# Top-2 of 8 experts: every expert in every turn, or only the chosen pair in sorted blocks behind the last turn

### Which function is being tuned?

```python
# x (64, 128, 128) f32, ctx (64, 120, 128) f32, mask (64, 1, 128, 120)
x = x + cross_attention_one_head(layernorm(x), ctx)          # keys and values from ctx
x = x + self_attention_16_heads(layernorm(x))                # projections mixed of 4 experts, per batch
x = x + masked_cross_attention_16_heads(layernorm(x), ctx, mask)
h = layernorm(x)
# F = 256, E = 8, K = 2, on all 8192 rows of h
logits = h @ router_w.T
top, idx = top_k(logits, 2); probs = softmax(top)
combine = zeros(T, 8).at[arange(T)[:, None], idx].add(probs)
hmid = gelu(einsum('th,efh->etf', h, w1) + b1[:, None, :])   # every expert
y = einsum('etf,ehf->eth', hmid, w2) + b2[:, None, :]
x = x + einsum('eth,te->th', y, combine)                     # six of eight weights are 0
```

### What was edited?

The expert loop leaves the turn. In a turn, GpSimd now marks for each row its pair of experts among 64 cells (28 can occur), TensorE counts with triangular and all-ones matrices how many earlier rows have the same pair, and GpSimd scatters each row (normalised row, residual with b2 added, two weights, row number: 260 floats) to its pair's region in DRAM. Behind the last turn, a table of blocks is computed; the end of each region is filled up with empty rows; and 60 blocks (a constant: (8192 + 28 x 255) // 256 + 1) of 256 rows run one after the other, each with the weights of its two experts loaded from DRAM by register. The results are scattered to the output by row number. The weights of all experts are no longer held in SBUF.

The pieces stand in this order: SyncE behind the last turn, GpSimd in the turn (`pairs` at step j = 4 of the back phase, `places` at 10, `scatter` at 13) and behind the last turn, ScalarE (`turned(i)`, then `gelu(i - 1)`), VectorE in the turn and in block i, TensorE.

```diff
-    STEPS = SLOTS + HN + 3
+    STEPS = SLOTS + 16
+    BLOCKS = (B * TOK + PAIRS * (BLK - 1)) // BLK + 1
+        rw = [sb(f"rw{i}", [P, 2, WIDE]) for i in range(3)]
+        we = [[sb(f"we{i}{k}", [P, HID + FC * P + FC]) for k in range(2)] for i in range(3)]
...
+            sp.dma_start(block_at(DUMMY), empty[:]).then_inc(filled, 16)
+            sp.wait_ge(fin_s, 4)
+            for e in range(E1):
+                for f in range(e):
+                    row = sp.value_load(fill_at[0:1, e * E1 + f:e * E1 + f + 1], min_val=0, max_val=DUMMY - BLK)
+                    sp.dma_start(block_at(row), empty[:]).then_inc(filled, 16)
+            sp.wait_ge(filled, 16 * (PAIRS + 1))
+            sp.wait_ge(sc_d, 16 * GROUP * NG)
+            sp.wait_ge(fin_s, 11)
+            for i in range(BLOCKS):
+                row, high, low = (sp.value_load(tab_i[0:1, k, i:i + 1], min_val=0, max_val=most)
+                                  for k, most in enumerate((DUMMY, E1 - 1, E1 - 1)))
+                if i >= 3:
+                    sp.wait_ge(by_p, 2 * (i - 2))
+                    sp.wait_ge(by_s, i - 2)
+                sp.dma_start(rw[i % 3][:], block_at(row)).then_inc(row_in[i % 3], 16)
+                for k, e in enumerate((high, low)):
+                    sp.dma_start(we[i % 3][k][:], d["experts"][bass.ds(e, 1), :, :]
+                                 .rearrange("o p c -> p (o c)")).then_inc(we_in[i % 3], 16)
...
+            def pairs(d_):
...
+                nc.gpsimd.tensor_tensor(both[:], high, low, ALU.mult).then_inc(rt, 1)
+                gp.wait_ge(rt, at(d_, "rt", 2))
+                nc.gpsimd.tensor_tensor(oh[:], both[:], tri[:].rearrange("p (o e) f -> p o e f", o=1)
+                                        .broadcast_to([P, GROUP, E1, E1]), ALU.mult).then_inc(rt, 1)
+                for b in range(GROUP):
+                    gp.wait_ge(rt, at(d_, "rt", 3 + b))
+                    nc.gpsimd.tensor_tensor(seen[:, b + 1, :], seen[:, b, :],
+                                            oh[:, b].rearrange("p e f -> p (e f)"), ALU.add).then_inc(rt, 1)
...
+            def scatter(d_):
+                gp.wait_ge(red_s, at(d_, "red_s", 2))
...
+                for b in range(GROUP):
+                    nc.gpsimd.indirect_dma_start(
+                        sorted_rows[:, :], bass.IndirectOffsetOnAxis(ap=dest[:, b:b + 1], axis=0),
+                        RW[:, b, :], None, bounds_check=DUMMY - 1, oob_is_err=False).then_inc(sc_d, 16)
...
+            for i in range(BLOCKS):
+                gp.wait_ge(by_s, i + 1)
+                gp.wait_ge(at_out, i + 1)
+                for t in range(2):
+                    nc.gpsimd.indirect_dma_start(
+                        d["out"].rearrange("b t c -> (b t) c"),
+                        bass.IndirectOffsetOnAxis(ap=where[i % 3][:, t:t + 1], axis=0),
+                        res[i % 3][:, t, :], None, bounds_check=OUT_ROWS - 1,
+                        oob_is_err=False).then_inc(out_d[i % 3], 16)
...
-                    if d_ is not None and 1 <= j < HN + 1:
-                        gelu(t, d_, j - 1)
...
+            def turned(i):
+                act.wait_ge(bx_p, i + 1)
+                act.wait_ge(bh_p, 2 * (i - 1)) if i >= 2 else None
+                nc.scalar.activation(xt[i % 2][:], x_bank[i % 2][:, 0:2 * P], ACT.Copy).then_inc(bx_s, 1)
+
+            def gelu(i):
+                act.wait_ge(by_p, 2 * (i - 1)) if i >= 2 else None
+                act.wait_ge(we_in[i % 3], 32 * (i // 3 + 1))
+                for k in range(2):
+                    act.wait_ge(bh_p, 2 * i + k + 1)
+                    for f in range(FC):
+                        nc.scalar.activation(hid[i % 2][k][:, f, :], h_bank[k][:, f * 2 * P:(f + 1) * 2 * P], ACT.Gelu,
...
-                    if d_ is not None and j >= 4 and j % 2 == 0:
-                        accumulate(t, d_, (j - 4) // 2)
+                    if d_ is not None and j == 12:
+                        dve.wait_ge(rt, at(d_, "rt", 10))
+                        nc.vector.tensor_reduce(red[:], prod[:], AX_X, ALU.add).then_inc(red_s, 1)
+                        dve.wait_ge(red_s, at(d_, "red_s", 1))
+                        nc.vector.tensor_copy(dest[:], red[:, 2, :]).then_inc(red_s, 1)
...
+                dve.wait_ge(row_in[i % 3], 16 * (i // 3 + 1))
+                dve.wait_ge(out_d[i % 3], 32 * (i // 3)) if i >= 3 else None
+                nc.vector.tensor_copy(where[i % 3][:], src[:, :, 2 * P + 2]).then_inc(at_out, 1)
+                dve.wait_ge(by_p, 2 * i + 2)
+                for t in range(2):
+                    last = nc.vector.scalar_tensor_tensor(out=tmp[i % 2][:, t, :], in0=y[:, 0, t, :],
+                                                          scalar=src[:, t, 2 * P:2 * P + 1], in1=src[:, t, P:2 * P],
+                                                          op0=ALU.mult, op1=ALU.add)
+                last.then_inc(by_t, 1)
+                dve.wait_ge(by_t, i + 1)
+                for t in range(2):
+                    last = nc.vector.scalar_tensor_tensor(out=out[:, t, :], in0=y[:, 1, t, :],
+                                                          scalar=src[:, t, 2 * P + 1:2 * P + 2], in1=tmp[i % 2][:, t, :],
+                                                          op0=ALU.mult, op1=ALU.add)
+                last.then_inc(by_s, 1)
...
+            def positions(d_):
+                pe.wait_ge(rt, at(d_, "rt", 7))
+                pe.wait_ge(tk[1], at(d_, "tk1", 1))
                 for b in range(GROUP):
-                    for f in range(FC):
...
+                    mm(psA[:, b * CELLS:(b + 1) * CELLS], pre[:], oh[:, b].rearrange("p e f -> p (e f)"), stop=False)
+                    last = mm(psA[:, b * CELLS:(b + 1) * CELLS], ones[:], seen[:, b, :], start=False)
+                last.then_inc(pos_p, 1)
...
+            def turn(i):
+                pe.wait_ge(row_in[i % 3], 16 * (i // 3 + 1))
+                pe.wait_ge(bx_s, i - 1) if i >= 2 else None
+                for t in range(2):
+                    last = nc.tensor.transpose(x_bank[i % 2][:, t * P:(t + 1) * P], rw[i % 3][:, t, 0:P], ident[:])
+                last.then_inc(bx_p, 1)
+
+            def hidden(i):
+                pe.wait_ge(we_in[i % 3], 32 * (i // 3 + 1))
+                pe.wait_ge(bx_s, i + 1)
+                for k in range(2):
+                    pe.wait_ge(bh_s, 2 * FC * (i - 1) + FC * (k + 1)) if i >= 1 else None
+                    for f in range(FC):
+                        last = mm(h_bank[k][:, f * 2 * P:(f + 1) * 2 * P], we[i % 3][k][:, f * P:(f + 1) * P],
+                                  xt[i % 2][:])
+                    last.then_inc(bh_p, 1)
+
+            def outputs(i):
+                if i >= 2:
+                    pe.wait_ge(by_s, i - 1)
...
+                    pe.wait_ge(bh_s, 2 * FC * i + FC * (k + 1))
+                    for t in range(2):
+                        for f in range(FC):
+                            last = mm(y_bank[i % 2][:, (2 * k + t) * P:(2 * k + t + 1) * P],
+                                      hid[i % 2][k][:, f, t * P:(t + 1) * P],
+                                      we[i % 3][k][:, HID + f * P:HID + (f + 1) * P], start=f == 0, stop=f == FC - 1)
+                    last.then_inc(by_p, 1)
+
+            for i in range(BLOCKS + 2):
+                if i < BLOCKS:
+                    turn(i)
+                if 1 <= i < BLOCKS + 1:
+                    hidden(i - 1)
+                if i >= 2:
+                    outputs(i - 2)
```

More of the change, by code:

```diff
@@ L56 @@
 UNITS = 2 * GROUP
-AHEAD = 4
+BLK = 256
+WIDE = 260
 PARTS = (0, 32, 64, 96)
@@ L100, in build @@
     FC = HID // P
-    HN = E1 * FC
-    STEPS = SLOTS + HN + 3
+    STEPS = SLOTS + 16
+    CELLS = E1 * E1
+    PAIRS = E1 * (E1 - 1) // 2
+    CAP = B * TOK + BLK
+    DUMMY = PAIRS * CAP
+    BLOCKS = (B * TOK + PAIRS * (BLK - 1)) // BLK + 1
+    OUT_ROWS = B * TOK
+    sorted_rows = nc.dram_tensor("sorted_rows", (DUMMY + BLK, WIDE), F32).ap()
     NG = B // GROUP
@@ L223, in build @@
         attT = sb("attT", [P, P])
-        hid = [sb(f"hid{i}", [P, GROUP * P]) for i in range(AHEAD)]
+        RW = sb("RW", [P, GROUP, WIDE])
+        chosen = sb("chosen", [P, GROUP, E1])
+        both = sb("both", [P, GROUP, E1, E1])
+        oh = sb("oh", [P, GROUP, E1, E1], BF16)
+        seen = sb("seen", [P, GROUP + 1, CELLS], BF16)
+        posb = sb("posb", [P, GROUP, CELLS])
+        prod = sb("prod", [P, 3, GROUP, CELLS])
+        red = sb("red", [P, 3, GROUP])
+        dest = sb("dest", [P, GROUP], U32)
+        idrow = sb("idrow", [P, GROUP])
+        step512 = sb("step512", [P, GROUP])
+        rows_done = sb("rows_done", [P, 1])
+        empty = sb("empty", [P, 2, WIDE])
+        cnt_i = sb("cnt_i", [CELLS, 1], I32)
+        nb_i = sb("nb_i", [CELLS, 1], I32)
+        nbc = sb("nbc", [CELLS, 1])
+        nbb = sb("nbb", [CELLS, P])
+        fill_at = sb("fill_at", [1, CELLS], I32)
+        nbr = sb("nbr", [P, CELLS])
```

(156 more changed lines are left out.)

114 lines of the change are left out of this document (53 added, 61 removed).

### What does the profiler show before the change?

How to read it: one execution, slowest core, us unless ns; L and a number is a source line. 1 busy time by engine, 2 the same in 40 slices (tenths; PEclk the granted TensorE clock), 3 DMA queues, 4 the chain that set the end, 5 groups by cost and what they waited for, 6 DMA issues and landing times.

```text
span 2029.3 us, 38772 instructions
## 1 busy us (share of the span) xinstructions
PE 1734.2 (85%) x12692; PEld 1133.5 (56%) x12692; DVE 1376.1 (68%) x4003; ACT 1224.0 (60%) x2898; POOL 242.1 (12%) x416
## 2 busy tenths in 40 slices
PE   3579898897988989898898989889898988979987
PEld 1345565555555655555565556556555655655655
DVE  1477758576785867768586776858678586866653
ACT  1366567574765747576575656657575675746653
POOL 2020101101010110101111010111101011010100
PEclk9778999888999999999998999989899999988988
DMA  3000000000000000000000000000000000000000
GB/s 103 9 12 6 6 11 7 15 5 5 10 5 15 5 5 16 5 10 5 15 5 5 16 5 10 5 15 5 5 16 5 10 5 11 1 6 6 1 6 6
DMA packets 36462, 21.40 MB, mean 11 GB/s; under 512 B 10976, under 2 KB 35712, under 8 KB 36096
## 3 DMA queue, kind: packets, MB, share of 16 engines
q1 hardware_dynamic: 36352, 20.24, 3.6%
HBM read 16.04 MB, written 4.19 MB: 10 GB/s over the span
## 4 chain that ended last, share of the span: by engine, by line
PE 62%; DVE 24%; issue 7%; ACT 6%; SPq 0%; DVEq 0%; DMA 0%; POOL 0%; ACTq 0%; POOLq 0%
PE psS L976 27%; PE psA L976 11%; PE psT L1150 9%; DVE nm L843 5%; PE psO L976 5%; PE psX L976 4%; DVE wc L965 4%; PE psT L976 2%; DVE X L901 2%; PE psX L1184 1%; ACT pr L580 1%; DVE nm L847 1%; DVE sd L855 1%; ACT L636 1%; PE psX L1012 1%
## 5 line engine op out<-in xcount | busy, mean ns | idle before, releaser
L843 DVE TENSOR_REDUCE nm<-psS 128x4 f32<-128x480 f32 (+1 forms) x512 | 341.7, 667 | 167.2 <-PE psS L976 166.1
L564 ACT ACTIVATE pt<-psT 128x1024 f32<-128x1024 f32 (+1 forms) x256 | 263.2, 1028 | 199.6 <-PE psT L1150 197.5
L976 PE MATMUL psS<-km,qg 32*128 32x480 f32 (+1 forms) x1024 | 298.6, 660 | 27.3 <-DVE sd L855 27.3
L636 ACT ACTIVATE hid<-psS,mo_b 128x512 f32<-128x512 f32 x256 | 178.8, 699 | 205.9 <-PE psS L976 204.3
L580 ACT ACTIVATE pr<-psS,nm 128x120 f32<-128x120 f32 (+1 forms) x1024 | 289.0, 375 | 7.3 <-DVE nm L847 6.8
L1150 PE MATMUL psT<-ident,pr 128*120 128x128 f32 (+1 forms) x2048 | 288.4, 287 | 0.0
L976 PE MATMUL psS<-XD,mo_w 128*128 128x512 f32 x512 | 278.4, 644 | 2.4 <-ACT hid L636 1.8
L1150 PEld LDWEIGHTS psT<-ident,pr 128*120 128x120 f32 (+1 forms) x2048 | 245.9, 147 | 43.7 <-ACT pr L580 22.7
L573 ACT ACTIVATE pr<-sd 128x512 f32<-128x512 f32 (+1 forms) x256 | 158.1, 617 | 109.3 <-DVE sd L855 109.3
L855 DVE TENSOR_TENSOR sd<-psS,nm 128x512 f32<-128x512 f32 (+1 forms) x256 | 172.7, 675 | 24.8
L901 DVE SCALAR_TENSOR_TENSOR X<-psS,wgt,X 128x128 f32<-128x128 f32 x256 | 71.8, 343 | 156.4 <-PE psS L976 156.4
(11 more groups left out here) (156 smaller groups left out, 2423.6 us busy)
## 6 DMA issues: line engine op xcount, KB each, us to landing
X<-in_x SPq DMA_DIRECT2D x16, 256.0 KB, 2.8
out_x<-X SPq DMA_DIRECT2D x16, 256.0 KB, 2.3
ctx_in<-in_ctx SPq DMA_DIRECT2D x16, 240.0 KB, 3.1
msk_in<-in_mask SPq DMA_DIRECT2D x16, 240.0 KB, 2.7
mo_w<-in_mo_w SPq DMA_DIRECT2D x2, 1024.0 KB
ff_w<-in_ff_w SPq DMA_DIRECT2D x1, 768.0 KB
xa_w<-in_xa_w SPq DMA_DIRECT2D x1, 256.0 KB
xb_w<-in_xb_w SPq DMA_DIRECT2D x1, 256.0 KB
```

What stands on the lines that cost most here:

```text
L564: nc.scalar.activation(pt[i % 2][0:nk], psT[0:nk].rearrange("p a (h t) -> p (a h) t", t=P), ACT.Copy).then_inc(pt_s, 1)
L636: nc.scalar.activation(hid[n % AHEAD][:], h_bank[n % 2][:], ACT.Gelu, bias=mo_b1[:, n // FC, n % FC:n % FC + 1]).then_inc(h_s, 1)
L843: nc.vector.tensor_reduce(m, src, AX_X, ALU.max, negate=True).then_inc(nm_s, 1)
L976: return nc.tensor.matmul(out, lhsT, rhs, start=start, stop=stop, **kw)
```

### How fast was the old version?

| | us |
|---|---|
| median of 3 runs (lowest, highest) | 2023.54 (2021.26, 2032.02) |
| the profiled execution, its span | 2032.24, 2029.3 |
| TensorE busy | 1734.2 (85%) |
| VectorE busy | 1376.1 (68%) |
| ScalarE busy | 1224.0 (60%) |
| GpSimd busy | 242.1 (12%) |
| the chain that ended last: TensorE, VectorE, ScalarE | 62%, 24%, 6% |
| Gelu on ScalarE, 256 of 128x512 | 178.8 |
| experts' sums on VectorE, 512 of 128x128 | 71.8 + 72.0 |
| one turn (transposes of ctx_in at 1000.39 and at 1119.73) | 119.34 |

### What was expected?

The prediction took the blocks to be bound by waiting for row fetches and the back phase by VectorE and a serial routing chain: 2023.5 - 235 (turns) + 45 (table, fills, first block) + 590 (blocks) = 2424, predicted 2420 us, range 2260 to 2550.

### Faster or slower?

The kernel now needs 21.8% more time.

The changed kernel takes 2465.35 us (median of 4 runs, 2462.79 to 2470.5) against 2022.92 us of the kernel before (4 runs): 1.218 times as long, 95% interval 1.2156 to 1.2209. The prediction was 2420 us, in a range of 2260 to 2550.

A forecast was written before the change was run, and what follows sets the result against it.

The forecast's parts named there:

- the ring: Blocks: block i's row fetch waits for block i-3's outputs and sums, so a block takes near 10 us, not TensorE's 4.2.
- about 1 us of hand-overs: Blocks: part of the near 10 us per block, beside 1.5 us sums, 2.8 us fetch and 4.3 us TensorE.
- perhaps a lower granted clock: Blocks: a possible slower TensorE clock, named within the near 10 us per block without a size of its own.
- the experts' 31 us of TensorE: Back phase of a turn: eight experts over four batches take about 31 us of TensorE, which the change removes.
- only 14 us shorter: Turns: back phase falls from 51 to some 37 us, held by VectorE and a serial routing chain; 235 us in all.
- table, fills and the first block: Behind the last turn, overlapping nothing: fills of 7.5 MB about 30 us, table chain and first block 15 us more.
- the blocks at 590 us: Behind the turns: 60 blocks, run whatever the routing, at near 10 us each.
- The other side: Blocks at TensorE's 4.2 us (252 us), turns 20 us shorter (320 in all), ending at 2000 us; faster by over 0.5%: 0.04.

### Why was the prediction right: a ring of one fetch, and little to win in the turn?

**The main cause.** The changed kernel takes 2465 us instead of 2023 us because the experts left a place where they cost 18 us a turn and came to one where nothing else runs, and where each of 60 blocks waits in a ring: its rows are fetched only when the work before it is done. In the profiled executions the turns became 210 us shorter (about 201 us against the median of the kernel before); behind them came 35 us of table and fills and 610 us of blocks. Of the 610 us, the ring is the larger part: with a fourth buffer for rows and weights alone the kernel took 2126 us, 339 us less, and the blocks 263 us.

**The ring.** I had said that a block takes near 10 us though TensorE needs 4.2 us, because the rows of block i are fetched when the sums of block i-3 are done, and TensorE stands in order: those outputs last, then the transposes of block i, with nothing between. That was right. The block in the timeline of the change is 10.6 us: 1.5 us from the last output to the next fetch, 2.8 us to its landing, 6.3 us of TensorE. When the weights' loads were left out of all but three blocks, a third of the reading remained and the time didn't change (2467.8 us), so the weights' bytes are not what a block waits for. With one buffer more, which lets the fetch start a block earlier, the transposes hardly wait and a block takes 4.4 us. The Trainium skill, "DMA: Bandwidth & Descriptors", section "Anatomy of one DMA — SWDGE (gpsimd) path", fits about 2.0 us plus bytes at 436 GB/s for a transfer, an estimate of 2.6 us for these 266,240 bytes; the rows' fetches, though issued by SyncE, landed after 2.6 us in the median, so this trace agrees.

**The clock.** Beside 1.5 us of sums, 2.8 us of fetch and 4.3 us of TensorE I had set about 1 us of hand-overs and "perhaps a lower granted clock". It came out otherwise: in the block of the timeline 1.5, 2.8 and 6.3 us are all of the 10.6 us, so hand-overs beyond the 1.5 us are nothing and the clock costs 2 us. That the block was near right has some luck in it, since the hand-overs made room for the clock. The granted clock was 0.73 of full over the blocks, and the hidden products of a block took 3.62 us, where they take 1.89 us with the same shapes when TensorE doesn't wait before them. That is the 1.2 GHz level against 2.4 GHz: in this block the granted clock was 0.50 from the transposes to the end of the hidden products, behind 4.3 us of idle TensorE, and 1.00 in the last 1.3 us of the outputs. With the wait filled by 16 products without use per block, the clock in the blocks was 1.00 and the kernel took 2357 us, 109 us less for more work. So of the 339 us that the fourth buffer gave back some 109 us are the clock and the rest is the wait itself. The Trainium skill, "TensorE: Matmul & The Clock Gate", section "Part 1: The HAM clock gate", says that the clock follows how busy the engine has been recently; the run with the filled wait agrees.

**The turns.** I had said that without the experts' 31 us of TensorE a turn becomes only 14 us shorter, since the back phase is then held by a chain of VectorE and GpSimd work, the routing in it; 235 us in all. It became 11.9 us shorter, 210 us in all (about 201 against the median), so this is the term that was sized wrong, by 25 to 34 us.

The 14 us were given in one sum, without a price for the routing by itself. The runs give both parts: the kernel before with all experts left out took 1730 us, 18.3 us a turn less than before, and the routing gives back 6.4 us of that. Of the 6.4 us 3.0 went when the scatters were moved two steps back (2423 us, 42 us less). In the change, four scatters of about 1.28 us each stand on GpSimd before the reciprocal deviation of the next group, on which VectorE and then TensorE wait, and TensorE idles 10.5 us there; with the scatters behind it 4.4 us. Up to 0.9 us of the gain can be not the waiting but VectorE's normalisation, which the move took away from an addition on GpSimd. The place of the other 3.4 us is open.

That the experts cost 18 us a turn and not 31 I had put down to the chain alone. That was not shown: without the experts the remaining products on TensorE took 1369 us instead of 1196, at a granted clock of 0.83 instead of 0.93, so part of what their removal could have given may have gone to the clock, and no run says how much.

**What ran behind the turns.** I had priced table, fills and the first block at 45 us and the blocks at 590 us, 635 us in all; they took 645 us. The 28 fills alone took 31 us, for 7.5 MB. The number of blocks is a constant, as I had said: the queue of the output's scatters moved 0.22 MB in the 20 us from 2300 us on and 0.00 MB in the 20 us from 2340 us on, while the blocks kept their 10 us. In the same trace 14 pairs of these scatters start from 2341 us on, and they move next to nothing. So about 14 of the 60 blocks hold empty rows alone, nearly 120 us of the span. A number of blocks read from the table might have saved them with these inputs; that was not tried. The software queue in these two stretches of the change (packets, MB, share of 16 engines), one in each block of text:

```profile
q0 software_dynamic: 128, 0.22, 2.9%
```

```profile
q0 software_dynamic: 128, 0.00, 0.5%
```

**The other side.** I had said that the time could end at 2000 us if blocks ran at TensorE's 4.2 us and each turn became 20 us shorter. The first half came true with a fourth buffer: about 4.4 us a block (263 us for 60). The second did not: even with neither experts nor routing a turn became only 18.3 us shorter. Hence the kernel with the ring opened is still slower than before, 2126 against 2021 us: its 263 us of blocks and 35 us of table and fills stand alone, and TensorE's part of them, 237 us, is what the two chosen experts and the empty rows cost, with nothing under it. In the kernel before, all eight experts stood beside work of VectorE and GpSimd and cost 291 us.

### What carries over to other kernels?

Before work is cut out of a pipelined loop, ask what the loop would cost without it (here 291 us less, where TensorE spent some 500 us on it), and compare that with the price of the smaller work where it has nothing beside it. In a loop of blocks, count the buffers from the engine that stands in order: if the fetch of block i is released by what that engine does last before it needs block i, the third buffer hides nothing of it; a fourth took the block here from 10.0 to 4.4 us. A wait of TensorE has a second price in the granted clock of the products behind it, here 109 us. Work that is put ahead of a short operation on a quiet engine is not free because the engine is quiet; look who waits for that operation.

### What did the runs show of the hardware that I had not expected?

Adding TensorE work into a wait made the kernel faster by 109 us (2465 to 2357 us): the granted clock in the blocks rose from 0.73 to 1.00, and the hidden products of a block went from 3.62 to 1.89 us.

VectorE's normalisation slowed down beside GpSimd's element-wise work. In the change the same four instructions took 1.12 us where GpSimd had little to do and 2.06 us beside an addition of 128x512 (`XB`). With the scatters moved back, this addition came after them and the four took 1.18 us at the same place of the turn; in the kernel without experts, where it stands beside them, 2.04 us. So the two go together in these three runs; what holds VectorE was not tried.

```profile
1069.52 1.12 DVE L866 TENSOR_SCALAR xn<-X,mv,rstd 128x128 f32<-128x128 f32 x4
...
1129.42 1.25 POOL L538 TENSOR_TENSOR XB<-X,bo_a 128x512 f32<-128x512 f32 x1
1129.47 2.06 DVE L866 TENSOR_SCALAR xn<-X,mv,rstd 128x128 f32<-128x128 f32 x4 [6.62 <-POOL rstd L522]
```
